# Half of a mixture-of-experts layer moved from dense units to dispatched tiles

## The diff under test

The experts' units of the first half are replaced. For these 512 tokens the two choices of each token are counted per expert on TensorE (`ranks`), and every choice gets a row number in a DRAM buffer `xs` of 15 x 128 rows: eight tiles, one for each expert, and seven for what runs over. GpSimd scatters the normalised rows there with eight indirect transfers, SP loads them back in three parts and loads the weights of the seven overflow tiles at an expert number read from a register. Each tile is transposed, multiplied in plain f32 (six products) and stored to `ys`; eight indirect transfers gather the rows back and VectorE adds them by their shares. What stays dense are the shared expert of both halves and the eight experts of the second half, ten units; the tiles run after the first five of them. Transposes, logits and choices of the first half and the normalisation of the second move up in the order. The weights of the layer come in one array.

```diff
+        DENSE = [(0, SHARED), (1, SHARED)] + [(1, e) for e in range(E0)]
+        U1, FIRST = len(DENSE), 5
...
+            def slots_product(r):
+                pe.wait_ge(xs_ld[part_of(r)], 16)
...
+                pe.transpose(bank[3 + r % 2][:, 0:P], xs_sb[:, r], ident[:]).then_inc(xs_mm, 1)
...
+            def tile_w13(r):
+                pe.wait_ge(xs_ev, r + 1)
+                if r >= E0:
+                    pe.wait_ge(over_ld[r - E0], 16)
+                if r >= 3:
+                    pe.wait_ge(t_hid, r - 2)
+                for c in range(4):
+                    ins = pe.matmul(bank[r % 3][:, c * P:(c + 1) * P], tile_w(r)[:, c * P:(c + 1) * P], xsT[:, r % 3],
+                                    start=True, stop=True)
+                ins.then_inc(t_mm, 1)
+
+            def tile_w2(r):
+                pe.wait_ge(t_hid, r + 1)
...
                 for c in range(2):
+                    ins = pe.matmul(y_tile(r)[:, 0:D], tile_hid[:, r % 3, c * P:(c + 1) * P],
+                                    tile_w(r)[:, (4 + c) * P:(5 + c) * P], start=c == 0, stop=c == 1)
+                ins.then_inc(t_y, 1)
...
             w13_products(0)
-            logits(6, 0, m1_gate)
-            pe.wait_ge(av_ev, 2 * HALVES)
+            ranks()
+            w2_products(0)
+            transposes(7, 1)
+            logits(7, 1, m1_gate)
+            x_ready(7)
             w13_products(1)
-            for u in range(U1):
+            w13_products(2)
+            for u in range(1, FIRST - 1):
...
+            for r in range(TILES - 2):
+                if r + 3 < TILES:
+                    slots_product(r + 3)
+                tile_w13(r + 2)
+                tile_w2(r)
```

On GpSimd and VectorE:

```diff
+            g.wait_ge(xs_zero, 16)
+            g.wait_ge(slot_rdy, 1)
+            scatter(0)
+            scatter(1)
+            scatter(2)
+            gate_power(3, 1, 2)
+            scatter(3)
             gate_power(2, 0, 2)
-            gate_power(3, 1, 2)
+            for b in range(Y_BUFS):
+                g.wait_ge(ys_st[b], 16 * TILES // Y_BUFS)
+            for i in range(HT):
+                gather(i)
...
+            choose()
+            residual(7, 1, [bank[2], bank[6]], av_mm, 2, av_hb, av_ev, range(1, 2))
             step(v.memset(comb1[:, 0], 1.0))
...
+            gated(0)
+            slots()
+            accumulate(0)
+            low_part(7, 1)
+            biased_best(1)
+            gated(1)
+            sigmoid_gates(1)
+            gated(2)
...
             for u in range(FIRST, U1):
                 accumulate(u)
                 if u + 2 < U1:
                     gated(u + 2)
...
+                if u == U1 - 3:
+                    collect()
```

More of the change, by code:

```diff
@@ L60 @@
 B2_ROWS = P
+W_COLS = 6 * P
+OVER = HC * 2 // P - 1
+TILES = E0 + OVER
+SHARED = E0
+Y_BUFS = 5
 def build(nc, t, out):
@@ L181, in build @@
         comb1 = sb("comb1", [P, E1, NT])
+        tri = sb("tri", [P, P])
+        limits_i = sb("limits_i", [P, E0, 3], I32)
+        limits = sb("limits", [P, E0, 3])
+        ends_i = sb("ends_i", [P, HT, E0], I32)
+        ends = sb("ends", [P, HT, E0])
+        over_at_i = sb("over_at_i", [P, E0], I32)
+        over_at = sb("over_at", [P, E0])
+        nth_i = sb("nth_i", [P, OVER, E0], I32)
+        nth = sb("nth", [P, OVER, E0])
+        idf = sb("idf", [P, HT, 2])
+        chosen = sb("chosen", [P, 2, HT, E0])
+        count = sb("count", [P, HT, E0])
+        over = sb("over", [P, E0, 3])
+        over_n = sb("over_n", [P, E0])
+        over_sum = sb("over_sum", [P, E0 + 1])
+        over_base = sb("over_base", [P, E0])
+        late = sb("late", [P, HT, E0])
+        place = sb("place", [P, HT, E0])
+        places = sb("places", [P, 2, HT, E0])
+        slot = sb("slot", [P, 2, HT], U32)
+        ended = sb("ended", [P, OVER, E0])
+        over_e = sb("over_e", [P, OVER], I32)
+        share = sb("share", [P, HT, 2])
+        nothing = sb("nothing", [P, D])
+        xs_sb = x_place[:, 0:TILES * D].rearrange("p (j d) -> p j d", d=D)
+        yg = x_place[:, TILES * D:(TILES + 2 * HT) * D].rearrange("p (k i d) -> p k i d", k=2, d=D)
+        over_at_x = (TILES + 2 * HT) * D
+        over_w = [x_place[:, over_at_x + o * W_COLS:over_at_x + (o + 1) * W_COLS] for o in range(4)]
+        over_w += [att_w[:, o * W_COLS:(o + 1) * W_COLS] for o in range(OVER - 4)]
+        tile_sa = m0_w1[:, 0:6].rearrange("p (b a) d -> p b (a d)", a=2)
+        tile_hid = m0_w2[:, 0:6].rearrange("p (b a) d -> p b (a d)", a=2)
+        xsT = m0_gamma[:, 0:3]
+        ysb = w2c[:, 0:Y_BUFS]
+        xs = nc.dram_tensor("xs", (TILES * P, D), F32).ap()
+        ys = nc.dram_tensor("ys", (TILES * P, D), F32).ap()
         hid0 = x_place[:, 0:2 * HC].rearrange("p (a c) -> p a c", c=HC)
@@ L289, in build @@
         out_st = sem("out_st")
+        t_mm = sem("t_mm")
+        t_silu = sem("t_silu")
+        t_hid = sem("t_hid")
+        t_y = sem("t_y")
+        t_ev = sem("t_ev")
+        count_rdy = sem("count_rdy")
+        rank_mm = sem("rank_mm")
+        slot_rdy = sem("slot_rdy")
+        over_rdy = sem("over_rdy")
+        xs_zero = sem("xs_zero")
+        scattered = sem("scattered")
+        XS_PARTS = ((0, 3), (3, 8), (8, TILES))
+        xs_ld = [sem(f"xs_ld{i}") for i in range(len(XS_PARTS))]
+        over_ld = [sem(f"over_ld{o}") for o in range(OVER)]
+        xs_mm = sem("xs_mm")
+        xs_ev = sem("xs_ev")
+        ys_st = [sem(f"ys_st{b}") for b in range(Y_BUFS)]
+        gathered = [sem(f"gathered{i}") for i in range(HT)]
+        summed = sem("summed")
         blk = ctx.enter_context(nc.Block())
@@ L316, in y1, with y_tile, part_of @@
             if u == U1 - 1 and i >= 2:
-                return bank[0]
-            return bank[6 + (u % 2 if u >= E1 else 0)]
+                return bank[2]
+            return bank[6 + (u % 2 if u >= 3 else 0)]
+        def y_tile(r):
+            return bank[5 if r % 2 else 7]
+        def part_of(j):
+            return next(i for i, (j0, j1) in enumerate(XS_PARTS) if j < j1)
         @blk.sync
@@ L341, in _ @@
             sp.dma_start(m0_gamma[:], t["m0_gamma"].unsqueeze(0).broadcast_to([P, E0, D])).then_inc(gamma_ld, 16)
-            for dst, name in ((m1_w13, "m1_w13"), (m1_w2, "m1_w2")):
-                sp.dma_start(dst[:], t[name]).then_inc(m1_ld, 16)
+            sp.dma_start(m1_w[:], t["m1_w"].rearrange("e p k -> p e k")).then_inc(m1_ld, 16)
+            sp.wait_ge(consts, 1)
+            sp.dma_start(xs.rearrange("(j p) d -> p j d", p=P),
+                         nothing[:].unsqueeze(1).broadcast_to([P, TILES, D])).then_inc(xs_zero, 16)
             def store(i0, i1):
@@ L347, in store @@
                              h[:, i0:i1]).then_inc(out_st, 16)
-            sp.wait_ge(acc_rdy, E1)
+            sp.wait_ge(over_rdy, 1)
+            for o in range(OVER):
+                e = sp.value_load(over_e[0:1, o:o + 1], min_val=0, max_val=SHARED)
+                sp.dma_start(over_w[o], t["m1_w"][bass.ds(e, 1)].rearrange("e p k -> (e p) k")).then_inc(over_ld[o], 16)
+            sp.wait_ge(scattered, 16 * 2 * HT)
+            for i, (j0, j1) in enumerate(XS_PARTS):
+                sp.dma_start(xs_sb[:, j0:j1], xs[j0 * P:j1 * P, :].rearrange("(j p) d -> p j d", p=P)
+                             ).then_inc(xs_ld[i], 16)
+            for r in range(TILES):
+                sp.wait_ge(t_ev, r + 1)
+                sp.dma_start(ys[r * P:(r + 1) * P, :], ysb[:, r % Y_BUFS]).then_inc(ys_st[r % Y_BUFS], 16)
+            sp.wait_ge(summed, HT)
             store(0, HT)
@@ L387, in _ @@
             step(g.iota(iota_i[:], pattern=[[0, NT], [1, E0]], base=0, channel_multiplier=0))
+            g.memset(nothing[:], 0.0)
+            g.memset(over_sum[:], 0.0)
+            g.iota(limits_i[:], pattern=[[0, E0], [P, 3]], base=P, channel_multiplier=0)
+            g.iota(ends_i[:], pattern=[[0, HT], [P, E0]], base=P, channel_multiplier=0)
+            g.iota(over_at_i[:], pattern=[[-P, E0]], base=(E0 - 1) * P, channel_multiplier=0)
+            step(g.iota(nth_i[:], pattern=[[1, OVER], [0, E0]], base=0, channel_multiplier=0))
+            g.tensor_copy(limits[:], limits_i[:])
+            g.tensor_copy(ends[:], ends_i[:])
+            g.tensor_copy(over_at[:], over_at_i[:])
+            g.tensor_copy(nth[:], nth_i[:])
+            step(g.memset(tri[:], 1.0))
+            g.affine_select(out=tri[:], in_=tri[:], compare_op=ALU.is_gt, fill=0.0, base=0,
+                            pattern=[[1, P]], channel_multiplier=-1)
             g.tensor_copy(iota8[:], iota_i[:]).then_inc(consts, 1)
@@ L479, in _, with split_w13 @@
             root(5, 1)
[L481 to L484, removed]
+            def split_w13(i):
+                high, low = w13[i]
+                e = (SHARED + i) % E1
+                g.wait_ge(m1_ld, 16)
+                if i in (4, 5):
                     g.wait_ge(h_mm, U0)
-                if e in (6, 7):
+                if i in (6, 7):
                     g.wait_ge(q_mm, HALVES * NH)
```

(244 more changed lines are left out.)

30 lines of the change are left out of this document (16 added, 14 removed).

## What the kernel has to compute

```python
shared = jax.nn.silu(xt @ sw1) * (xt @ sw3) @ sw2
scores = xt @ gate_w.T
_, idx = jax.lax.top_k(scores + biases, K)       # K = 2
topv, _ = jax.lax.top_k(scores, K)
p = jax.nn.sigmoid(topv)
p = p / jnp.sum(p, axis=-1, keepdims=True)
h = jax.nn.silu(jnp.einsum('td,edh->eth', xt, w1)) * jnp.einsum('td,edh->eth', xt, w3)   # hidden width 256
y = jnp.einsum('eth,ehd->etd', h, w2)
onehot = jax.nn.one_hot(idx, E, dtype=xt.dtype)  # E = 8
comb = jnp.einsum('tk,tke->te', p, onehot)
out = jnp.einsum('te,etd->td', comb, y) + shared
```

## The kernel as it stood

| what | us |
|---|---|
| median of 3 runs (215.35 to 217.41) | 217.29 |
| the profiled execution's own time | 215.32 |
| its span, first to last instruction | 213.5 |
| TensorE busy (91% of the span) | 194.4 |
| VectorE busy (68%) | 145.2 |
| ScalarE busy (48%) | 103.3 |
| GpSimd busy (38%) | 81.8 |

### Profiler output for the unedited kernel

How to read it: one execution, slowest core, us unless ns; L and a number is a source line. 1 busy time by engine, 2 the same in 40 slices (tenths; PEclk the granted TensorE clock), 3 DMA queues, 4 the chain that set the end, 5 groups by cost and what they waited for, 6 DMA issues and landing times.

```text
span 213.5 us, 3989 instructions
## 1 busy us (share of the span) xinstructions
PE 194.4 (91%) x1362; PEld 168.7 (79%) x1362; DVE 145.2 (68%) x500; ACT 103.3 (48%) x302; POOL 81.8 (38%) x100
## 2 busy tenths in 40 slices
PE   0797979799999699979999999999999999999994
PEld 0697868798888578747698998888898888888894
DVE  0176396598999997969797557855645784655554
ACT  2001559879799788948753635222332222232220
POOL 5047378765676567279998105000000300000000
PEclk9999999999999999999999999999999999999999
DMA  5959993000000000000000000000000000000001
GB/s 145 404 208 399 405 414 150 2 3 0 2 3 2 2 0 3 0 0 5 0 3 0 3 0 2 0 3 2 0 0 3 0 25 24 3 0 0 5 0 49
DMA packets 3444, 12.10 MB, mean 57 GB/s; under 512 B 456, under 2 KB 1760, under 8 KB 2912
## 3 DMA queue, kind: packets, MB, share of 16 engines
q1 hardware_dynamic: 3088, 11.67, 14.2%
q10 hardware_dynamic: 336, 0.17, 0.4%
HBM read 11.32 MB, written 0.52 MB: 55 GB/s over the span
## 4 chain that ended last, share of the span: by engine, by line
PE 67%; ACT 11%; DVE 9%; issue 5%; DMA 5%; POOL 2%; DVEq 0%; ACTq 0%; POOLq 0%
PE bank L993 14%; PE bank L695 11%; PE bank L697 10%; PE bank L696 10%; PE bank L941 6%; PE bank L816 3%; DMA x_all<-in_x 3%; DVE x_all L1201 3%; PE bank L929 2%; ACT sqy L603 2%; PE bank L909 2%; DMA gru_w<-in_gru_w 2%; PE bank L706 2%; PE bank L813 1%; ACT xH L521 1%
## 5 line engine op out<-in xcount | busy, mean ns | idle before, releaser
L679 ACT ACTIVATE gru<-bank 128x512 f32<-128x512 f32 x36 | 21.5, 597 | 56.2 <-PE bank L697 56.2
L993 PEld LDWEIGHTS bank<-m_w,gru 128*128 128x128 f32 x288 | 34.6, 192 | 2.0 <-issue 0.7
L993 PE MATMUL bank<-m_w,gru 128*128 128x128 f32 x288 | 35.0, 275 | 0.1
L1301 DVE TENSOR_TENSOR gru<-gru,bank 128x512 f32<-128x512 f32 x36 | 24.5, 686 | 15.2 <-PE bank L697 10.4
L1313 DVE SCALAR_TENSOR_TENSOR h<-bank,comb,h 128x128 f32<-128x128 f32 x72 | 20.3, 344 | 14.1 <-PE bank L993 14.0
L469 POOL TENSOR_TENSOR h<-h,x_all 128x512 f32<-128x512 f32 x15 | 19.1, 1276 | 11.3 <-DVE x_all L1201 7.7
L718 PE MATMUL bank<-x_all 128*128 128x128 f32 x96 | 14.4, 316 | 7.1 <-DMA x_all<-in_x 6.9
L428 POOL TENSOR_TENSOR gw<-base_e,gwt 128x4 f32<-128x4 f32 (+1 forms) x4 | 6.3, 1570 | 36.7 <-DVE gwt L1329 36.6
L718 PEld LDWEIGHTS bank<-x_all 128*128 128x128 f32 x96 | 13.8, 229 | 7.5 <-issue 7.2
L603 ACT ACTIVATE sqy<-bank 128x128 f32<-128x128 f32 x64 | 16.8, 279 | 5.3 <-PE bank L816 5.3
L392 POOL TENSOR_TENSOR rstd<-ve,expo 128x4 f32<-128x4 f32 x8 | 8.5, 1066 | 25.9 <-DVE ve L1031 25.8
(11 more groups left out here) (200 smaller groups left out, 444.5 us busy)
## 6 DMA issues: line engine op xcount, KB each, us to landing
m_w<-in_m_w SPq DMA_DIRECT2D x1, 2304.0 KB, 15.1
x_all<-in_x SPq DMA_DIRECT2D x1, 1536.0 KB, 7.1
x_all<-in_x SPq DMA_DIRECT2D x1, 1152.0 KB, 8.5
m_w<-in_m_w SPq DMA_DIRECT2D x1, 1152.0 KB, 17.4
m_w<-in_m_w SPq DMA_DIRECT2D x2, 512.0 KB, 4.8
x_all<-in_x SPq DMA_DIRECT2D x1, 768.0 KB, 6.0
att_w<-in_wkT SPq DMA_DIRECT2D x1, 516.0 KB, 5.3
att_w<-in_wqT SPq DMA_DIRECT2D x1, 512.0 KB, 4.5
```

The lines of the kernel that those rows point to most:

```text
L679: act.activation(sa[:, q % 3], bank[q % 3][:], ACT.Silu).then_inc(silu_rdy, 1)
L993: ins = pe.matmul(y1(u, i)[:, i * D:(i + 1) * D], hid1[:, u % 2, c, i * P:(i + 1) * P], m1_w2[:, e, c], start=c == 0, stop=c == 1)
L1301: v.tensor_tensor(hid1[:, u % 2, c], sa[:, r], bank[3 + r][:], ALU.mult).then_inc(hid1_rdy, 1)
```

## A guess before measuring

TensorE was taken to set the end: 137 + 18.3 + 21.7 + 22.9 = 200 us; with 1 to 3 us of waits and a 4.7 us tail it ends at 206 to 208. Predicted 210.0 us, between 205.5 and 215.0.

## On the chip

Change in run time: -3.1%.

The kernel after the change takes 209.49 us (median of 4 runs, 208.24 to 210.64), the kernel before beside it 217.32 us; the ratio is 0.9694, 95% interval 0.9645 to 0.9743. The profiled execution took 208.24 us with a span of 206.5 us, against 213.5 us: 7.0 us less. Executions of one kernel differ by some 2 us with TensorE's mean granted clock, but at like clock about 7 us came off either way: 215.3 to 215.5 us became 208.36 at 1.00, and 217.2 to 217.4 us at 0.98 became 210.6 at 0.97.

The account below looks back on a forecast made before the run.

Parts of the forecast that it names:

- The main cause: On TensorE, eight dense expert units (36.6 us) give way to fifteen tiles (21.7 us), net 14.9 us less.
- The start of unit 1: First products of the first unit needing the second half: put at about 137 us, behind normalisation, high and low parts, logits.
- the slot arithmetic: After the second half's normalisation, ahead of unit 1: about ten small VectorE steps of about 0.2 us.
- Waits of 1 to 3 us inside: Waits of 1 to 3 us added to TensorE's units and tiles from about 137 us on.
- Scatter hidden: Scatter has some 20 us under dense units, so it was expected to be hidden.
- the slower outcome: Indirect transfers cost GpSimd several microseconds; late gates, slots and gather cost 10 us or more, about 219 us; slower chance 0.08.
- old tail of 4.7 us: Stretch at the kernel's end, carried over from the kernel before: 4.7 us added after TensorE's units and tiles.

## Looking back

### Why the prediction was right, and where its steps were not

The forecast was 210.0 us (205.5 to 215.0); 209.49 was measured. Its sum gave a span of 206 to 208 us, and 206.5 was measured; by which step the sum became 210.0 us of time the prediction didn't say. The median of 209.49 lies between two executions near 208.3 us and two near 210.6, so that it came so near is in part luck.

**The main cause, right.** On TensorE, eight dense units of 4.57 us (36.6 us) made way for fifteen tiles of 1.45 us (21.7 us): 14.9 us net. In the trace after, a tile takes 1.44 us with no idle time. With only ten of the fifteen tiles computed, the tile stage fell from 21.76 to 14.52 us, 1.45 us for each tile left out, with the scatter and all loads unchanged, so TensorE paced it and not the bringing of rows and weights. TensorE's busy time fell by 11.9 us, as new counting products (1.25 us) and a stretch at half clock (1.6 us) were added; the span fell by 7.0.

**Where the other 7.9 us went.** Ahead of unit 1 (the first dense unit that needs the second half), 3.9 us: TensorE stood 2.34 us for `xT`, the transposed half that the logits read, of the second half and 0.33 us for that of the first, and the counting products took 1.25 us (129.79 to 131.04). Then 1.6 us in the stretch from unit 1's first products to the first tile (20.14 us against 18.5); 0.5 us idle behind the tiles; 1.4 us at the end. That is 7.4 us; about half a microsecond of small gaps isn't assigned.

**The start of unit 1, right in time, one link wrong.** The prediction put it at about 137 us, without a sum, as the second half's normalisation, the slot arithmetic, the high and low parts and the logits now stand ahead of it; it was 136.76. But the slot arithmetic, some 2 us of that chain, ran mostly beside other links and held it for 0.3 us at most. The end of the chain was three copies of 0.6 to 0.7 us in series, the high part, the low part and then the whole for the logits, in which TensorE stood 2.34 us.

**Waits of 1 to 3 us inside, right in size, but one cause was not foreseen.** From unit 1 to the last product it took 2.5 us more than its units and tiles. The prediction priced all of it at full clock. Behind the 2.34 us of idle time the granted clock was at half, 1.2 GHz, until about 141 us. With ten idle-filling passes put there it stayed at 1.00 under the same weight loads (DMA share 0.94 to 1.06); with the loads moved later and the idle stretch kept, it fell all the same. So the idle stretch, not the loads, brought it about, though not in every execution: one had a mean clock of 1.00. The Trainium skill, "TensorE: Matmul & The Clock Gate", section "HAM oscillation — how this bites in real kernels", says that a TensorE left waiting for data can drop to half clock and start its next work cold; the trace agrees, already behind a wait of 2.34 us, with 0.43 us a pass instead of 0.23.

**"Scatter hidden", right for the tiles, wrong for GpSimd's order.** The prediction took the scatter to lie hidden under dense units. The rows were there in time, and an indirect transfer cost about 1 us of GpSimd, not the several that the slower outcome needed. But the second half's gates stood behind six of them, which held VectorE and through it TensorE. This wait and the low clock cover the same microseconds, so filling the idle stretch alone left the span at 206.6 us, with VectorE standing 2.70 us for the gates instead of 1.14. With the filling and the gates moved ahead of two of those transfers the stretch from unit 1 to the first tile fell from 20.14 to 18.60 us and the kernel took 207.18 us. The Trainium skill, "DMA: Bandwidth & Descriptors", section "SWDGE vs HWDGE vs iDMA", says that GpSimd's own cores compute the descriptors of such transfers; the trace agrees in that each kept GpSimd busy, for about 0.96 us.

**The tail, mis-sized; the errors cancelled.** From the end of the last product to the end of the span the prediction counted an "old tail of 4.7 us". It had counted from 208.85 us, where the chain of waits goes over to VectorE, but TensorE worked on to 210.62: the old tail is 2.9 us. And it took the sums of gathered rows for hidden. The gather was, but the eight additions ran from 199.3 to 202.0 us on VectorE, ahead of the last two accumulations, and the new tail was 4.3 us. With half of them moved one unit earlier it was 3.0 us. That 4.7 and 4.3 lie so close is luck: one error made up for the other.

### What to carry to other kernels

When sparse work replaces dense work on the engine that sets the end, price both by rows of that engine, then look for what the dense work had been covering: here a chain of normalisation that had run under units which needed only the other half. Idle time on TensorE can be paid twice, once as a wait and once as the clock behind it, and a second wait may hide under the low clock, so that removing one of the two wins little. Read a tail from the engine's last instruction, not from where the chain of waits leaves that engine, and see which small operations of the helping engine stand ahead of its last work.

### What the runs showed of the hardware

An idle stretch of 2.33 to 2.34 us was followed by half clock in each of the five profiled executions that had it, for 3.4 us in the kernel after the change (137.5 to 140.9) and for about 7 us in the one with its weight loads moved later. It does not follow every time: one execution of the kernel after had a mean clock of 1.00. A shorter idle stretch, 1.14 to 1.15 us at about 30 to 31 us, stands in all eight profiles; the clock fell to half behind it in four (with the loads moved later, with half of the additions earlier, with the filling and the gates, with the gates alone) and stayed at 1.00 in the other four, the kernels before and after among them. From the transposes behind that stretch to the first pass that reads `w1H` it took 11.2 us in the kernel after, 11.7 with the filling and the gates and 13.2 with half of the additions earlier, so it cost 0.5 to 2.0 us there. The spread of whole executions thus has more than one place to come from: the kernel before, whose TensorE is busy 9.95 of the 10 us from 130 to 140, took from 215.3 to 217.4 us. The Trainium skill, "TensorE: Matmul & The Clock Gate", section "What's actually happening", says that the count of cold products differs between runs of one kernel; the runs here agree, with mean clocks from 0.974 to 1.00 in the four executions of the kernel after.

An indirect transfer of 128 rows of 512 bytes kept GpSimd 0.96 to 1.20 us, with 0.3 us between two, and landed 2.5 us (gather) or 4.4 us (scatter, beside other loads) after its issue, by the median in the kernel after.
